# Maxima subtracted by rows made in the same step, and sums over terms that lie next to each other

## The chip, the cores and the metric

The kernel runs as one program on all 8 cores of one Trainium2 chip. Each core works on its own part of the batch (two of sixteen images) and none waits for another. The metric is device time in microseconds of the slowest core. A core has five engines with queues of their own, which run in order and meet only through semaphores: TensorE (PE, with its weight loads PEld), VectorE (DVE), ScalarE (ACT), GpSimd (POOL) and SyncE (SP), which here issues the DMAs.

## The reference

Two convolutions on signs, then four attention layers with two feed-forward blocks, then a mixture of experts; in each, tokens are 1024 of 64 values per image. What the change touches is in the attention. Per head (8 of 32 values), with C = 4 tokens in a block:

```python
kc = kb.mean(3)                      # means of 4 keys
vc = vb.mean(3)
sc = einsum('bhsd,bhnd->bhsn', q, kc) * scale
pc = msoftmax(sc, blk_end <= t)      # compressed attention
oc = pc @ vc
sel_scores = where(not_own, pc, -1)
top_idx = top_k(sel_scores, 1)       # first hit of the maximum
sk, sv = keys, values of blocks [own, top_idx]
of = msoftmax(q . sk) @ sv           # 8 positions
ow = msoftmax(q . kw) @ vw           # window of 2 tokens
o  = g0*oc + g1*of + g2*ow
```

The kernel needs the maximum of each query's scores twice: the exponentials are taken of scores less the maximum, and the block that is picked is the first one whose score less the maximum is not below zero. The subtraction has to be exact to the last bit, so the maximum is split into a high part, rounded to TensorE's fp32r format, and a low part, the rest.

## The kernel before, in words

Attention is a pipeline of 16 groups of heads (`GIS`; 4 heads of one image and layer) of 12 units each. A unit `k` is one head and some of its 8 tiles of 128 queries: four tiles that see half of the blocks (`nk` = 1), or two tiles that see both halves (`nk` = 2, twice). So 192 units, and per head one unit of four tiles and two of two. Each engine's queue is written out by hand as `step(gi, k)`, one step per unit, which does a different stage of four units at a time: unit k (the step's own), `one` = k-1, `two` = k-2, `three` = k-3.

TensorE's step (lines 1164 to 1182), in this order: `scores(k)` (L1088, L1090: queries by blocks); `compressed(two)` (L1139); `gather(three, 0)` (L1160, the selected keys and values); `first_hit(two)` (L1123, L1125); `gather(three, 1)`, only where `three` has four tiles; `scores_t(one)` (blocks by queries: L1102, the mask L1104, and L1109, which subtracts the high parts and adds the low ones, two products per tile); and then "pieces", the projections and outputs of neighbouring groups, as a plan sets them (L1021, L1022 and others).

VectorE's step begins with `unit_max(k)` (L1318), the maximum over the scores. ScalarE's step: the copies of pieces; `max_parts(one)` (L834 for the high parts, then L908 once per tile for the low ones); `keep_compressed(two)`; `keep_selected(three, 0)` (`v_sel`); `pick_first(two)` (L931); `keep_selected(three, 1)`; `probabilities(one)` (L923, the exponentials) and `hot_keys(one)` (L916).

`scores_t(one)` waits for `low_max` of the unit before the step's own, `first_hit(two)` for `hot_ready`.

Beside this, GpSimd makes the weighted values of the group before: `weigh_tile` (L598) writes up to nine terms of 128 values per tile of queries into `v_prod`, term by term, and `weighted_values` (L797) adds them in pairs for the first four tiles. VectorE's `weighted_sum` (L1428) sums over the terms, one or two tiles in each of steps 6 to 11. Behind the last group VectorE also weighs every other tile itself (`weighted_tile`, L1418). `v_prod` has two buffers. GpSimd's `deviation` (L719, L100) serves the layer norms.

## Time and profile before

| what | value |
|---|---|
| median of 3 runs | 1170.58 us (1157.26 to 1191.63) |
| the profiled execution | 1160.91 us; span of its slowest core 1159.2 us |
| spans of the 8 cores | 1146.8 to 1159.2 us |
| busy: TensorE, its weight loads | 1025.2 us (88%), 878.2 us (76%) |
| busy: VectorE, ScalarE, GpSimd | 862.2 us (74%), 801.3 us (69%), 649.6 us (56%) |
| attention steps | 192, from about 58 to 1000 us |

Busy times are of one core. TensorE's products are pipelined and overlap, so a product's own time is longer than the spacing of two. In rows of the timeline neighbouring instructions of one group are merged, and the time in brackets is the idle time of the engine ahead of them, with what ended it. Some records of products are missing.

### The profile page before, as it was taken

What the parts mean: (1) busy time and instruction counts of PE and PEld (TensorE: products, weight loads), DVE (VectorE), ACT (ScalarE), POOL (GpSimd) and SP (SyncE); (2) the same over time, 40 slices, a digit from 0 to 9 for tenths busy, and PEclk for the clock granted to TensorE, in tenths of its full rate; (3) what the DMA queues carried; (4) which work ended last, traced back from release to release, by engine and by line L of the source; (5) the groups of instructions that cost most, each with busy time, mean ns of one, the idle gap of its engine ahead of it and who ended that gap; (6) DMA issues with size and microseconds to landing.
All of it is one profiled execution on the core that took longest, in us unless ns stands there. A gap on an engine that the chain in (4) does not pass through costs nothing. (4 is left out here: it accounts for less than half of the span.)

```text
span 1159.2 us, 22552 instructions; the slowest of 8 cores (1146.8 to 1159.2 us)
## 1 busy us (share of the span) xinstructions
PE 1025.2 (88%) x7452; PEld 878.2 (76%) x7548; DVE 862.2 (74%) x1576; ACT 801.3 (69%) x2522; POOL 649.6 (56%) x801
## 2 busy tenths in 40 slices
PE   4499999999999999799998999999999999708998
PEld 3288888888888888688887888888888888605543
DVE  4343887888778778875787678877887787896754
ACT  3358787878777887576865787788777877405553
POOL 2241485958576757654867557766775767531000
PEclk9679999999999999988998899999999999858999
DMA  3132133203220422022310432032212220000000
GB/s 86 27 85 58 32 73 77 57 16 92 56 48 9 95 71 51 6 48 54 70 33 1 94 79 51 18 85 52 53 33 69 62 71 20 10 0 19 5 5 10
DMA packets 39490, 54.52 MB, mean 47 GB/s; under 512 B 11280, under 2 KB 29136, under 8 KB 39248
## 3 DMA queue, kind: packets, MB, share of 16 engines
q1 hardware_dynamic: 39216, 52.78, 19.1%
q8 instruction: 63, 1.03, 0.4%
q14 instruction: 51, 0.42, 0.1%
q10 hardware_dynamic: 160, 0.30, 0.1%
HBM read 5.85 MB, written 1.05 MB: 6 GB/s over the span
## 5 line engine op out<-in xcount | busy, mean ns | idle before, releaser
L1160 PE MATMUL bank<-kv_part,pick 128*128 128x256 f32 x1536 | 249.4, 299 | 1.5 <-DVE k_selected L1331 0.9
L1428 DVE TENSOR_REDUCE o_tok<-v_prod 128x128 f32<-128x512 f32 (+2 forms) x124 | 185.0, 1512 | 43.6 <-POOL v_prod L797 43.6
L1139 PEld LDWEIGHTS bank<-v_block_mean,prob_t 128*128 128x128 f32 x1536 | 194.1, 195 | 24.6 <-issue 21.6
L1160 PEld LDWEIGHTS bank<-kv_part,pick 128*128 128x128 f32 x1536 | 202.7, 192 | 9.7 <-ACT pick L931 1.1
L1139 PE MATMUL bank<-v_block_mean,prob_t 128*128 128x34 f32 x1536 | 196.3, 273 | 11.0 <-ACT prob_t L923 10.3
L923 ACT ACTIVATE prob_t<-bank 128x512 f32<-128x512 f32 x192 | 114.9, 598 | 95.2 <-PE bank L1109 94.0
L598 POOL TENSOR_TENSOR v_prod<-v_sel,exps 128x512 f32<-128x512 f32 x124 | 134.3, 1083 | 78.0 <-DVE o_tok L1428 54.1
L755 POOL TENSOR_TENSOR v_prod<-tok_queries,tok_keys 128x256 f32<-128x256 f32 (+1 forms) x64 | 107.0, 1681 | 95.7 <-DVE exps L1371 66.2
L1331 DVE TENSOR_TENSOR k_selected<-bank,tok_queries 128x256 f32<-128x256 f32 x256 | 104.1, 419 | 75.5 <-ACT v_sel L834 75.2
L1318 DVE TENSOR_REDUCE c_scores<-bank 128x2 f32<-128x512 f32 (+1 forms) x192 | 131.7, 686 | 23.7 <-PE bank L1090 18.8
L834 ACT ACTIVATE v_sel<-bank 128x256 f32<-128x256 f32 x256 | 97.4, 381 | 55.1 <-PE bank L1160 55.1
L908 ACT ACTIVATE max_part<-c_scores,max_part 128x1 fp32r<-128x1 f32 x512 | 116.2, 286 | 6.2
L931 ACT ACTIVATE pick<-bank 128x512 fp32r<-128x512 f32 x192 | 114.2, 595 | 0.8 <-PE bank L1125 0.6
L916 ACT ACTIVATE hot_t<-bank 128x512 bf16<-128x512 f32 x192 | 113.4, 590 | 0.0
L1109 PE MATMUL bank<-minus_identity,max_part 128*128 128x128 f32 (+1 forms) x512 | 111.6, 320 | 0.0
L1102 PE MATMUL bank<-q_stack,k_stack 128*128 128x256 f32 (+1 forms) x320 | 92.2, 353 | 16.9 <-ACT max_part L908 16.5
L1338 DVE TENSOR_REDUCE f_scores<-k_selected 128x8 f32<-128x256 f32 (+1 forms) x192 | 97.6, 508 | 6.3
L1088 PE MATMUL bank<-k_stack,q_stack 128*128 128x128 f32 (+1 forms) x512 | 94.9, 288 | 5.6 <-DMA q_stack<-q_parts 3.1
L598 POOL TENSOR_TENSOR v_prod<-tok_values_gates,exps 128x128 f32<-128x128 f32 (+1 forms) x124 | 92.9, 749 | 0.0
L1088 PEld LDWEIGHTS bank<-k_stack,q_stack 128*128 128x128 f32 x512 | 79.8, 194 | 15.9 <-issue 7.0
L1109 PE MATMUL bank<-identity_f32r,max_part 128*128 128x128 f32 (+1 forms) x512 | 91.4, 281 | 0.0
L1109 PEld LDWEIGHTS bank<-minus_identity,max_part 128*128 128x128 f32 x512 | 81.6, 200 | 1.8
(283 smaller groups left out, 2176.1 us busy)
## 6 DMA issues: line engine op xcount, KB each, us to landing
q_stack<-q_parts SPq DMA_DIRECT2D x256, 128.0 KB, 2.3
k_stack<-k_part SPq DMA_DIRECT2D x256, 32.0 KB, 1.9
prev_keys<-tok_keys SPq DMA_DIRECT2D x32, 63.5 KB
prev_values<-tok_values_gates SPq DMA_DIRECT2D x32, 63.5 KB
w_in<-attn_w SPq DMA_DIRECT2D x4, 396.0 KB, 3.3
q_parts<-moe_w SPq DMA_DIRECT2D x1, 1024.0 KB, 5.8
conv_w_raw<-conv_w SPq DMA_DIRECT2D x2, 288.0 KB, 4.9
tokens_dram<-tokens SPq DMA_DIRECT2D x2, 256.0 KB, 2.0
```

Of the source, the lines that this page charges most:

```text
L598: return eng.tensor_tensor(out, values, spread(w, DH), ALU.mult)
L755: g_.tensor_tensor(out, q, k, ALU.mult).then_inc(m["local_prod"], 1)
L908: last = nc.scalar.activation(low[:, j, head:head + 1], c_sc[g][:, 0, j, head:head + 1], ACT.Identity, bias=high[:, j, head:head + 1].bitc ...
L916: nc.scalar.activation(hot_t[k % 2][:], ST[:, :], ACT.Relu, bias=1.0, scale=STEEP).then_inc(m["hot_ready"], 1)
L923: nc.scalar.activation(prob_t[k % 2][:], ST[:, :], ACT.Exp, scale=SCALE).then_inc(m["prob_ready"], 1)
L931: nc.scalar.activation(pick[k % 2][:], FI[:, :], ACT.Relu).then_inc(m["pick_ready"], 1)
L1088: mm(ps[:, i * nk * P:(i + 1) * nk * P], qs[:, head, tile_cols(j)], ks[:, head, 0:nk * P], start=i == 0, stop=False)
L1109: last = mm(by_half[:, :, i * P:(i + 1) * P], part[:, j, head:head + 1].to_broadcast([P, P]), ident[:].unsqueeze(1).to_broadcast([P, nk, P ...
L1139: last = mm(PV[:, i * VW:(i + 1) * VW], prob_t[k % 2][:, tile_cols(f * len(tiles) + i)], vc[g][:, f, head, :], start=f == 0, stop=f == nk - 1)
L1160: last = mm(GA[n % 2][:, t * 2 * GD:(t + 1) * 2 * GD], pick[k % 2][:, tile_cols(f * len(tiles) + j - tiles[0])], cols, start=f == 0 and a ...
L1318: v.tensor_reduce(top, sc, X_AXIS, ALU.max).then_inc(m["max_ready"], 1)
L1428: v.tensor_reduce(o_tok[:, j, :], src.rearrange("p c n -> p n c"), X_AXIS, ALU.add).then_inc(m["o_ready"], 1)
```

## The change

The maxima. `minus_ident_r` and the parts per group (`max_part`) go. ScalarE's `max_parts` now serves the step's own unit k, and writes high parts into columns 0 to 3 and low parts into columns 4 to 7 of a 128x128 tile, `max_pair`. TensorE turns it with one product (`transpose_max(k)`) into rows of the first-hit bank `FI`; ScalarE copies them into SBUF (`keep_rows(k)`, 128x128). In the next step `scores_t` uses the rows as the moving operand, and a column of `row_signs` (-1 at row i, +1 at row 4 + i) as weights, so one product per tile subtracts both parts. `first_hit` waits until the rows of the unit after its own are copied out of its bank.

The terms. `v_prod` is laid out value by value with its nine terms side by side (stride of 36 bytes between values), `v_sel` too with its four; the products, pair sums and sums are rewritten for it. The count of instructions of GpSimd stays.

`deviation` is split in two for one of the layer norms: its product by the gain comes ahead of tile 0 of the weighted values, the power ahead of tile 1.

```diff
@@ ScalarE
                 def max_parts(gi, g, k):
-                    high, low = max_part[g]
+                    high, low = (max_pair[k % 2][:, lo:lo + len(tiles)] for lo in (0, MOST))
                     act.wait_ge(m["max_ready"], gi * UNITS + k + 1)
-                    copy(high[:, js, head], c_sc[g][:, 0, js, head]).then_inc(m["high_max"], 1)
+                    copy(high, c_sc[g][:, 0, js, head]).then_inc(m["high_max"], 1)
                     act.wait_ge(m["high_max"], gi * UNITS + k + 1)
...
+                def keep_rows(gi, g, k):
+
+                    act.wait_ge(m["rows_done"], gi * UNITS + k + 1)
+                    copy(max_rows[k % 2][:], FI[:, 0:P]).then_inc(m["rows_copied"], 1)
...
                     one, two, three = (behind(gi, k, lag) for lag in (1, 2, 3))
-                    if one:
-                        max_parts(*one)
                     if two:
                         keep_compressed(*two)
...
                         keep_selected(*three, 1)
+                    if k < UNITS:
+                        max_parts(gi, gi % GROUPS, k)
                     if one:
                         probabilities(*one)
                         hot_keys(*one)
+                    if k < UNITS:
+                        keep_rows(gi, gi % GROUPS, k)
@@ TensorE
                 def scores_t(gi, g, k, follows):
...
-                    pe.wait_ge(m["low_max"], u0 + k + 1)
...
-                    for part, ident in zip(max_part[g], (st.minus_ident_r, st.ident_r)):
-                        for i, j in enumerate(tiles):
-                            last = mm(by_half[:, :, i * P:(i + 1) * P], part[:, j, head:head + 1].to_broadcast([P, P]),
-                                      ident[:].unsqueeze(1).to_broadcast([P, nk, P]), start=False,
-                                      stop=part is max_part[g][1] and i == len(tiles) - 1)
+                    pe.wait_ge(m["rows_copied"], u0 + k + 1)
+                    for i in range(len(tiles)):
+                        last = mm(by_half[:, :, i * P:(i + 1) * P], row_signs[:, i:i + 1].to_broadcast([P, P]),
+                                  max_rows[k % 2][:].unsqueeze(1).to_broadcast([P, nk, P]), start=False, stop=i == len(tiles) - 1)
                     last.then_inc(m["scored_t"], 1)
+
+                def transpose_max(gi, g, k):
+
+                    pe.wait_ge(m["low_max"], gi * UNITS + k + 1)
+                    if gi * UNITS + k >= 2:
+                        pe.wait_ge(m["pick_ready"], gi * UNITS + k - 1)
+                    mm(FI[:, 0:P], max_pair[k % 2][:], st.ident_r[:], start=True, stop=True).then_inc(m["rows_done"], 1)
...
                     pe.wait_ge(m["hot_ready"], u0 + k + 1)
+                    pe.wait_ge(m["rows_copied"], min(u0 + k + 2, GIS * UNITS))
...
                     if one:
                         scores_t(*one, follows(one))
+                    if k < UNITS:
+                        transpose_max(gi, gi % GROUPS, k)
                     for p in at_step(gi, k):
                         piece(p)
@@ the terms
-        v_sel = [sb(f"v_sel{i}", [P, TILES, BLK, GD], F32) for i in range(GROUPS)]
+        v_sel = [sb(f"v_sel{i}", [P, TILES, GD, BLK], F32) for i in range(GROUPS)]
...
-        v_prod = [sb(f"v_prod{i}", [P, 2 * BLK + 1, GD], F32) for i in range(2)]
+        v_prod = [sb(f"v_prod{i}", [P, TERMS * GD], F32) for i in range(2)]
+        v_terms = [t[:].rearrange("p (n c) -> p n c", c=TERMS) for t in v_prod]
...
-            weigh(vp[:, 0:BLK], v_sel[g][:, j].rearrange("p c (h d) -> p c h d", h=GH), fw[:, BLK:, :])
+            eng.tensor_tensor(vp[:, :, :, 0:BLK], v_sel[g][:, j].rearrange("p (h d) c -> p h d c", h=GH),
+                              fw[:, :, BLK:].unsqueeze(2).to_broadcast([P, GH, DH, BLK]), ALU.mult)
...
-                        copy(v_sel[g][:, tiles[0]:tiles[-1] + 1, :, head * DH:(head + 1) * DH], kv_sel[:, :, 1]).then_inc(m["sel_copied"], 1)
+                        copy(v_sel[g][:, tiles[0]:tiles[-1] + 1, head * DH:(head + 1) * DH, :],
+                             kv_sel[:, :, 1].rearrange("p t c d -> p t d c")).then_inc(m["sel_copied"], 1)
...
-                        g_.tensor_tensor(sums, vp[:, 0:both, :], vp[:, BLK:BLK + both, :], ALU.add).then_inc(m["v_prod_ready"], 1)
+                        g_.tensor_tensor(sums, vp[:, :, 0:both], vp[:, :, BLK:BLK + both], ALU.add).then_inc(m["v_prod_ready"], 1)
...
-                    src = v_prod[j % 2][:, terms, :]
-                    v.tensor_reduce(o_tok[:, j, :], src.rearrange("p c n -> p n c"), X_AXIS, ALU.add).then_inc(m["o_ready"], 1)
+                    v.tensor_reduce(o_tok[:, j, :], v_terms[j % 2][:, :, terms], X_AXIS, ALU.add).then_inc(m["o_ready"], 1)
```

How the queues read at one place. TensorE before, from the first-hit product of a step whose own unit has four tiles up to the scores of the next step:

```order
L1125 MATMUL bank<-hot_t,minus_ones 128x256
L1160 MATMUL bank<-kv_part_0,pick 128x256 [waits k_prod_ready,pick_ready]
L1160 MATMUL bank<-kv_part_0,pick 128x256 x3
L1102 MATMUL bank<-q_stack,k_stack 128x256 [waits low_max,hot_ready]
L1102 MATMUL bank<-q_stack,k_stack 128x256
L1104 MATMUL bank<-mask_t_half,identity_bf 128x256
L1109 MATMUL bank<-minus_identity,max_part 128x2x128 x2
L1109 MATMUL bank<-identity_f32r,max_part 128x2x128 x2
L1088 MATMUL bank<-k_stack,q_stack 128x256 [waits max_ready]
```

TensorE in the changed kernel at the same place (its L1181 is L1160 of before, L1116 is L1102, L1118 is L1104, L1123 is L1109, L1103 is L1088, L1146 is L1125):

```order
L1146 MATMUL bank<-hot_t,minus_ones 128x256
L1181 MATMUL bank<-kv_part_0,pick 128x256 [waits k_prod_ready,pick_ready]
L1181 MATMUL bank<-kv_part_0,pick 128x256 x3
L1116 MATMUL bank<-q_stack,k_stack 128x256 [waits hot_ready]
L1116 MATMUL bank<-q_stack,k_stack 128x256
L1118 MATMUL bank<-mask_t_half,identity_bf 128x256
L1123 MATMUL bank<-max_rows,row_signs 128x2x128 [waits rows_copied]
L1123 MATMUL bank<-max_rows,row_signs 128x2x128
L1132 MATMUL bank<-identity_f32r,max_parts 128x128 [waits pick_ready,low_max]
L1103 MATMUL bank<-k_stack,q_stack 128x256 [waits max_ready]
```

The wait for `low_max` has moved from the first product of `scores_t`, where it was for the unit before, to a new product behind it, where it is for the step's own unit; the products on the maxima are two in place of four.

ScalarE before, in such a step, up to the low parts of the next step:

```order
L834 ACTIVATE o_cmp<-bank 128x2x34 [waits cmp_done]
L834 ACTIVATE v_sel<-bank 128x8x32 [waits gathered]
L931 ACTIVATE pick<-bank 128x512 [waits gathered,first_done]
L834 ACTIVATE v_sel<-bank 128x8x32 [waits gathered]
L923 ACTIVATE prob_t<-bank 128x512 [waits cmp_done,scored_t]
L916 ACTIVATE hot_t<-bank 128x512 [waits first_done]
L834 ACTIVATE max_part<-c_scores 128x4 [waits max_ready]
L908 ACTIVATE max_part<-c_scores,max_part 128x1 [waits high_max]
L908 ACTIVATE max_part<-c_scores,max_part 128x1 x3
```

ScalarE in the changed kernel, in the same step (L841 is L834 of before, L944 is L931, L916 is L908, L936 is L923, L929 is L916):

```order
L841 ACTIVATE o_cmp<-bank 128x2x34 [waits cmp_done]
L841 ACTIVATE v_sel<-bank 128x2x128 [waits gathered]
L944 ACTIVATE pick<-bank 128x512 [waits gathered,first_done]
L841 ACTIVATE v_sel<-bank 128x2x128 [waits gathered]
L841 ACTIVATE max_parts<-c_scores 128x4 [waits max_ready]
L916 ACTIVATE max_parts<-c_scores,max_parts 128x1 [waits high_max]
L916 ACTIVATE max_parts<-c_scores,max_parts 128x1 x3
L936 ACTIVATE prob_t<-bank 128x512 [waits cmp_done,scored_t]
L929 ACTIVATE hot_t<-bank 128x512 [waits first_done]
L841 ACTIVATE max_rows<-bank 128x128 [waits rows_done]
```

The high and low parts, five instructions in this step, stand now between the second `v_sel` and the exponentials of the same step; a copy of the rows follows behind `hot_t`.

## Rows read from the trace of the kernel before

**Rows 1.** The page of the slowest core: its span, busy time and share of TensorE.

```profile
span 1159.2 us, 22552 instructions; the slowest of 8 cores (1146.8 to 1159.2 us)
...
PE 1025.2 (88%) x7452; PEld 878.2 (76%) x7548; DVE 862.2 (74%) x1576; ACT 801.3 (69%) x2522; POOL 649.6 (56%) x801
```

**Rows 2.** Table of waits: engine, line, waited for, us in total, times, longest.

```profile
ACT prob_t L923 <- PE bank L1109: 94.0, 181, 2.9
...
DVE o_tok L1428 <- POOL v_prod L797: 43.6, 32, 4.5
...
PE bank L1102 <- ACT max_part L908: 16.5, 39, 1.5
...
PE bank L78 <- DVE h L110: 15.0, 5, 4.7
```

**Rows 3.** Timeline of TensorE, steps A, B, C: start us, us, group.

```profile
540.50 0.27 PE L1125 MATMUL bank<-hot_t,minus_ones 128*128 128x256 bf16 x1
...
541.70 0.40 PE L1109 MATMUL bank<-identity_f32r,max_part 128*128 128x256 f32 x2
541.94 0.41 PE L1021 MATMUL bank<-h_stack,w_tok 128*128 128x512 f32 x1
...
542.41 0.40 PE L1088 MATMUL bank<-k_stack,q_stack 128*128 128x256 f32 x2
...
542.88 1.05 PE L1139 MATMUL bank<-v_block_mean,prob_t 128*128 128x34 f32 x8
...
545.03 0.27 PE L1125 MATMUL bank<-hot_t,minus_ones 128*128 128x256 bf16 x1
...
546.00 0.61 PE L1109 MATMUL bank<-identity_f32r,max_part 128*128 128x128 f32 x4
546.45 0.44 PE L1021 MATMUL bank<-h_stack,w_tok 128*128 128x512 f32 x1
...
549.32 0.39 PE L1123 MATMUL bank<-hot_t,first_hit 128*128 128x512 bf16 x1
...
550.46 0.34 PE L1021 MATMUL bank<-w_tok,h_stack 128*128 128x396 f32 x1
```

**Rows 4.** Timeline of ScalarE in the same steps.

```profile
540.81 0.60 ACT L931 ACTIVATE pick<-bank 128x512 fp32r<-128x512 f32 x1
541.31 0.38 ACT L834 ACTIVATE v_sel<-bank 128x256 f32<-128x256 f32 x1
542.14 0.60 ACT L923 ACTIVATE prob_t<-bank 128x512 f32<-128x512 f32 x1 [0.45 <-PE bank L1109]
...
543.59 0.22 ACT L834 ACTIVATE max_part<-c_scores 128x4 fp32r<-128x4 f32 x1
543.84 0.85 ACT L908 ACTIVATE max_part<-c_scores,max_part 128x1 fp32r<-128x1 f32 x4
...
548.93 0.48 ACT L908 ACTIVATE max_part<-c_scores,max_part 128x1 fp32r<-128x1 f32 x2
```

**Rows 5.** Groups by shape: line, engine, operation, names, shapes, count, busy, mean ns.

```profile
L598 POOL TENSOR_TENSOR v_prod<-v_sel,exps 128x512 f32<-128x512 f32 x124 | 134.3, 1083 | 78.0 <-DVE o_tok L1428 54.1 <-DVE w_scores L1307 23.5
...
L1428 DVE TENSOR_REDUCE o_tok<-v_prod 128x128 f32<-128x512 f32 x47 | 49.7, 1057 | 43.6 <-POOL v_prod L797 43.6
...
L834 ACT ACTIVATE tok_keys<-bank 128x128 f32<-128x128 f32 x128 | 38.3, 300 | 2.5 <-POOL v_prod L755 1.9 <-PE bank L1022 0.5
...
L1428 DVE TENSOR_REDUCE o_tok<-v_prod 128x128 f32<-128x1152 f32 x15 | 33.4, 2226 | 0.0
...
L1307 DVE TENSOR_REDUCE f_scores<-v_prod 128x32 f32<-128x1024 f32 x16 | 18.7, 1167 | 0.0
...
L1381 DVE TENSOR_REDUCE denominators<-exps 128x32 f32<-128x256 f32 x16 | 6.7, 421 | 0.6
```

**Rows 6.** Timeline of TensorE after a long gap.

```profile
492.22 3.68 PE L78 MATMUL bank<-identity_f,h 128*64 128x128 f32 x32 [4.67 <-DVE h L110]
...
496.66 1.76 PE L1139 MATMUL bank<-v_block_mean,prob_t 128*128 128x34 f32 x8
```

More of the change, by code:

```diff
@@ L428, in attention_phase @@
         k_sel = [sb(f"k_selected{i}", [P, BLK, GD], F32) for i in range(2)]
[L430 removed]
+        v_sel = [sb(f"v_sel{i}", [P, TILES, GD, BLK], F32) for i in range(GROUPS)]
         o_cmp = [sb(f"o_cmp{i}", [P, TILES, GH, VW], F32) for i in range(GROUPS)]
         c_sc = [sb(f"c_scores{i}", [P, 2, TILES, GH], F32) for i in range(GROUPS)]
[L433 removed]
+        max_pair = [sb(f"max_parts{i}", [P, P], F32R) for i in range(2)]
+        max_rows = [sb(f"max_rows{i}", [P, P], F32R) for i in range(2)]
+        row_signs = sb("row_signs", [P, MOST], F32R)
         f_sc = [sb(f"f_scores{i}", [P, TILES, GH, 2 * BLK], F32) for i in range(GROUPS)]
```

67 lines of the change are left out of this document (36 added, 31 removed).

## The prediction

> **What bounds the kernel now.** I read the page first: the execution took 1159.2 us and TensorE is busy for 88% of it [rows 1]. Eight cores run the same program, and their spans lie close together, so one core's trace will do. A busy share does not say which wait ends last, so I went to the table of waits. TensorE waits little in the attention stage: 16.5 us for ScalarE's low parts of the maxima (39 times) and 15.0 us for the normalised tokens (5 times) [rows 2]. ScalarE waits 94.0 us for TensorE before its exponentials, 181 times for 192 units, some 0.5 us each. So TensorE paces the steps and ScalarE follows with half a microsecond of slack. VectorE stands off this path except where it waits 43.6 us for GpSimd's products [rows 2].
>
> The reader should then look at three consecutive steps, k = 3, 4 and 5 of one head group, on both engines [rows 3, 4]. I call them A (k divisible by 3: scores of the unit of four tiles), B (k = 1 mod 3) and C (k = 2 mod 3). There are 64 of each. In each, one thing matters: the stretch from the end of the first-hit product to the moment when TensorE begins the work that follows the products on the maxima.
> - A: the last first-hit product starts at 540.50 and lasts 0.27, so it ends at 540.77; the next work, L1021, starts at 541.94. Stretch 1.17 us.
> - B: it ends at 545.03 + 0.27 = 545.30; L1021 starts at 546.45. Stretch 1.15 us.
> - C: it ends at 549.32 + 0.39 = 549.71; L1021 starts at 550.46. Stretch 0.75 us.
>
> TensorE has no gap of note there, since the parts that it subtracts were made long before: ScalarE's L908 of step B stands at 543.84, in front of `o_cmp`, `v_sel` and `pick`, and is used at 546.00 [rows 3, 4].
>
> **The change, part by part: TensorE's products.** Half of the products on the maxima go. In A and C those are two products of 256 columns: from 541.70 to 541.94, 0.24 us. In B they are four of 128 columns: from 546.00 to 546.45, 0.45 us [rows 3]. Over the run 64 x (0.24 + 0.45 + 0.24) = 60 us of TensorE goes. Each unit gains one product of 128 columns. The four from 546.00 follow each other at 0.11 us; one that has to wait can't load its weights ahead, so I take 0.15, together 29 us. If nothing waited, the edit would give back 31 us.
>
> **The new wait.** But the new product `transpose_max(k)` stands ahead of the pieces and of the next step's scores in TensorE's queue, and it needs the low parts of unit k of the same step. ScalarE makes these only after `pick_first`, which needs this step's first-hit product. So a trip over ScalarE is now inside each step, and the products of `scores_t` are all that TensorE has to do beside it. Its length, from the end of the first-hit product:
> - hand-over 0.04 (540.77 to 540.81, `pick` starts); `pick` holds ScalarE for 0.50 (540.81 to 541.31) [rows 4].
> - only in A, a second `v_sel`: 0.38 long; I take 0.28, since a following operation starts about 0.1 before the end of the one ahead, as after `pick`.
> - `max_parts`: 0.25 from the copy to the first L908 (543.59 to 543.84), then 0.85 for four tiles (A) or 0.48 for two (B, C) [rows 4].
> - back to TensorE and through the product: 0.1 (my estimate, between the hand-over above and twice it) plus 0.15.
>
> Sum: A 0.04 + 0.50 + 0.28 + 0.25 + 0.85 + 0.25 = 2.17 us; B and C 0.04 + 0.50 + 0.25 + 0.48 + 0.25 = 1.52 us. Against the stretches above the steps grow by 1.00, 0.37 and 0.77 us, 2.14 us per head and **64 x 2.14 = 137 us** in all. The removed products do not enter: they lay in a stretch that is now set by ScalarE.
>
> **What is given back.** The 16.5 us for the low parts [rows 2] go, as scores now use rows that were copied a step earlier. Of the 15.0 us for the normalised tokens I take 12: they hang on a chain of VectorE and GpSimd, and slower steps leave it more time; the split of `deviation` lets GpSimd reach tile 0's products before it waits. Sum 28.5 us.
>
> **ScalarE.** One copy of 128x128 out of a bank per unit: a like copy takes 0.30 us [rows 5], 58 us of busy time at most. It follows `hot_keys` and is needed in the next step by `first_hit` and `scores_t`, over 2 us on. In A the exponentials start when the last small operation allows: 540.77 + 0.04 + 0.50 + 0.28 + 0.25 + 0.76 = 542.60 (0.76 of the 0.85 for the four, with the overlap above), where they started at 542.14, and end 0.60 later at 543.20 [rows 4]. TensorE's next step begins at 540.77 + 2.17 = 542.94 and reaches the product on the probabilities after its scores, 0.47 us later (542.41 to 542.88) [rows 3], at 543.41. So the copy costs nothing; without that cover it would cost up to 0.3 us per step, 58 us.
>
> **Terms innermost.** VectorE's sum over 512 values 512 bytes apart takes 1057 ns and over 1152 values 2226 ns: 1.83 ns per further value. A contiguous sum takes 1167 ns for 1024 values and 421 for 256 (in groups of 8): 0.97 ns per further value and 0.17 us fixed [rows 5]. So the sums of 512 come to 0.67 us and those of 1152 to 1.29, 0.39 and 0.94 us less. In the attention steps this is not on the path: it hides behind TensorE and makes `unit_max` earlier, which ScalarE now needs sooner. In the tail, where VectorE sums eight tiles in a row, it is: four of `weighted_tile`'s sums and four of `weighted_sum`'s, saving 0.39 to 0.94 each, some 5 us; VectorE's own products with a step of 36 bytes may take back as much. I take 4 us.
>
> GpSimd's products now write with a step of 36 bytes in place of contiguous rows. The trace has no such write. Its 124 products of 512 take 1083 ns [rows 5]; the lower bound is no change, the upper the factor of VectorE's strided read, 1.83/0.97 = 1.9. I take the lower, since GpSimd at 2.1 ns per value is slower than either of VectorE's rates, and keep 1.9 for the range. The same goes for `v_sel`, whose read from the bank now jumps 128 bytes per value: 0 to 0.2 us per copy.
>
> The Trainium skill speaks against this part: "SBUF — State Buffer", section Specifications (TRN2), says that SBUF is read and written in lines of 16 bytes, and that each step to another line costs extra. The strided sums agree with it, 1.83 against 0.97 ns per value. By that rule the products that now write at 36 bytes would slow down too; by the row of today's contiguous products they would not.
>
> **The sum.** 137 - 28.5 - 4 = +104.5 us. The profiled execution's own time is 1160.9 us, so 1265 us. The median of the runs shown is 1170.6, 10 us more, with a lowest of 1157.3; I stay with the profile's base. About 2% (23 us) can be told from no change.
>
> **Rivals.**
> - *The products' saving is kept (faster).* If ScalarE's parts came before TensorE has done its remaining products, the new product would not wait: -31 - 16.5 - 4 gives 1109 us. It turns to a gain where the trip is shorter than today's stretches, 1.17, 1.15 and 0.75 us. For it speaks that ScalarE is idle there (0.45 us before 542.14 [rows 4]); against it that `pick` and the parts of two tiles alone take 0.50 + 0.25 + 0.48 = 1.23 us.
> - *Only the A steps stall.* Were the overlap of ScalarE's small operations better when nothing stands behind them, B and C would come out even and A would cost 0.8 us: 51 - 28.5 - 4 = +19, 1180 us.
> - *The strided writes cost as much as the strided reads.* GpSimd's products per tile would grow by up to 1 us or more; in the steps where VectorE waits for them (32 times now) the maximum comes late, ScalarE waits in `max_parts` and TensorE behind it. With 1 us in 32 to 64 steps: 1297 to 1329, say 1305 us.
> - *TensorE's clock falls.* After the gap of 4.67 us before 492.22 the eight products on the probabilities take 1.76 us [rows 6] in place of 1.05 [rows 3]: that is the level of 1.2 GHz. Gaps of 0.4 to 1 us in each step would be new. If half of the attention steps ran at that level, each with some 3 us of dense products more, it would be 1265 + 96 x 3 = 1550 us.
>
> **How the numbers follow.** Forecast 0.64, saving kept 0.10, only A stalls 0.10 (six of these ten hundredths within 2%), strided writes 0.12, clock 0.04. Another 0.02 of the forecast's case I put within 2%. So faster 0.10, within 2% 0.08, slower 0.82. The range leaves out the first rival and the clock, and of the second its lower part: 1195 to 1315.
>
> **What would show it.** In the new trace: `transpose_max`'s product waits for ScalarE's last low part by 0.3 to 1.1 us in nearly each step, the largest wait of TensorE; its busy share falls to about 80%; the exponentials follow the low parts without a gap; sums of 1152 at about 1.3 us; GpSimd's products of 512 at 1.08 or up to 2. Wrong, if that wait is under 20 us in total, or if TensorE's waits name something else.

## The result, and the profile after

The changed kernel takes 1230.3 us in the median of four runs (1229.1 to 1233.4), the kernel before beside it 1164.9 in the median of four (1157.3 to 1191.6). In some executions the cores of one die show a lower granted clock than the others and the time is some per cent longer; ratios leave such executions out, so they can differ from the ratio of two medians. The ratio is 1.062, with an interval of 1.059 to 1.065: slower by 6%. The prediction was 1265 us, with a range of 1195 to 1315.

The page of the slowest core, its span and TensorE's busy time, answers to [rows 1]:

```profile
span 1229.4 us, 22109 instructions; the slowest of 8 cores (1221.2 to 1229.4 us)
...
PE 1004.0 (82%) x7132; PEld 853.9 (69%) x7228; DVE 803.5 (65%) x1579; ACT 832.4 (68%) x2713; POOL 644.0 (52%) x801
```

The table of waits (engine, line, waited for, us in total, times, longest us) answers to [rows 2]:

```profile
PE bank L1132 <- ACT max_parts L916: 144.2, 191, 3.4
...
ACT max_parts L841 <- DVE c_scores L1342: 14.1, 22, 2.8
...
PE bank L78 <- DVE h L110: 2.7, 5, 0.8
...
PE bank L1160 <- ACT prob_t L936: 1.0, 2, 0.8
...
ACT prob_t L936 <- PE bank L1123: 0.9, 2, 0.7
```

L1132 is the turning product. It waits in 191 of the 192 units, 144.2 us in all. Beside it TensorE's other waits are small, and ScalarE's wait for the scores has gone from 94.0 us to 0.9 (the last row): before, ScalarE followed TensorE; now TensorE follows ScalarE.

The timeline of TensorE in steps A, B and C, for [rows 3] (first-hit product, turning product, and what stands behind it; the bracket is the idle time ahead):

```profile
577.98 0.27 PE L1146 MATMUL bank<-hot_t,minus_ones 128*128 128x256 bf16 x1
...
580.20 0.33 PE L1132 MATMUL bank<-identity_f32r,max_parts 128*128 128x128 f32 x1 [0.86 <-ACT max_parts L916]
580.36 0.45 PE L1036 MATMUL bank<-h_stack,w_tok 128*128 128x512 f32 x1
...
583.31 0.27 PE L1146 MATMUL bank<-hot_t,minus_ones 128*128 128x256 bf16 x1
...
584.88 0.33 PE L1132 MATMUL bank<-identity_f32r,max_parts 128*128 128x128 f32 x1 [0.44 <-ACT max_parts L916]
585.04 0.45 PE L1036 MATMUL bank<-h_stack,w_tok 128*128 128x512 f32 x1
...
587.76 0.39 PE L1144 MATMUL bank<-hot_t,first_hit 128*128 128x512 bf16 x1
...
590.02 0.33 PE L1132 MATMUL bank<-identity_f32r,max_parts 128*128 128x128 f32 x1 [1.28 <-ACT max_parts L916]
590.19 0.39 PE L1036 MATMUL bank<-w_tok,h_stack 128*128 128x396 f32 x1
```

And ScalarE in step A, for [rows 4], with two rows of step C at the end:

```profile
578.29 0.60 ACT L944 ACTIVATE pick<-bank 128x512 fp32r<-128x512 f32 x1
578.78 0.38 ACT L841 ACTIVATE v_sel<-bank 128x256 f32<-128x256 f32 x1
579.06 0.20 ACT L841 ACTIVATE max_parts<-c_scores 128x4 fp32r<-128x4 f32 x1
579.29 0.85 ACT L916 ACTIVATE max_parts<-c_scores,max_parts 128x1 fp32r<-128x1 f32 x4
580.05 0.58 ACT L936 ACTIVATE prob_t<-bank 128x512 f32<-128x512 f32 x1
...
581.00 0.27 ACT L841 ACTIVATE max_rows<-bank 128x128 fp32r<-128x128 f32 x1
...
588.24 0.59 ACT L944 ACTIVATE pick<-bank 128x512 fp32r<-128x512 f32 x1
589.25 0.20 ACT L841 ACTIVATE max_parts<-c_scores 128x2 fp32r<-128x2 f32 x1 [0.42 <-DVE c_scores L1342]
```

The reader should follow step A across both. The first-hit product ends at 577.98 + 0.27 = 578.25, `pick` starts at 578.29, a second `v_sel` at 578.78, the parts at 579.06, the last low part ends at 580.14, the turning product starts at 580.20, and L1036 behind it at 580.36. The trip is 580.36 - 578.25 = 2.11 us. In B it is 585.04 - 583.58 = 1.46 us. In these two ScalarE has no gap in the whole trip. In C it is 590.19 - (587.76 + 0.39) = 2.04 us: there ScalarE stood idle for 0.42 us between `pick` and the parts, until VectorE had the maximum.

The groups by shape, for [rows 5]; VectorE first, then GpSimd:

```profile
L1451 DVE TENSOR_REDUCE o_tok<-v_prod 128x128 f32<-128x512 f32 x47 | 32.1, 682 | 29.8 <-POOL v_prod L804 29.7
L1451 DVE TENSOR_REDUCE o_tok<-v_prod 128x128 f32<-128x1152 f32 x15 | 20.2, 1348 | 0.7 <-POOL v_prod L602 0.4
...
L602 DVE TENSOR_TENSOR v_prod<-o_cmp,exps 128x128 f32<-128x128 f32 x4 | 2.1, 538 | 0.0
L602 DVE TENSOR_TENSOR v_prod<-tok_values_gates,exps 128x512 f32<-128x512 f32 x2 | 2.1, 1060 | 0.0
```

```profile
L605 POOL TENSOR_TENSOR v_prod<-v_sel,exps 128x512 f32<-128x512 f32 x124 | 130.6, 1053 | 100.6 <-DVE o_tok L1451 82.9 <-DVE w_scores L1331 17.5
...
L602 POOL TENSOR_TENSOR v_prod<-tok_values_gates,exps 128x512 f32<-128x512 f32 x30 | 33.9, 1130 | 0.0
```

To see where the time went I cut each trace at the attention stage: from the first product of `scores` to the end of the last gather. "Idle" is the time in which TensorE neither multiplies nor loads weights; the turning product's wait is taken from the tables of waits.

| | before | after | difference |
|---|---|---|---|
| attention stage, us | 941.8 | 1016.8 | +75.0 |
| TensorE busy in it | 883.2 | 860.4 | -22.8 |
| TensorE idle in it | 55.2 | 155.8 | +100.6 |
| of it, wait of the turning product | none | 144.2 | +144.2 |
| of it, all else | 55.2 | 11.6 | -43.6 |
| TensorE loading weights alone | 3.4 | 0.6 | -2.8 |
| outside the stage | 217.4 | 212.6 | -4.8 |

The two traces lack records of the same 96 first-hit products, so the differences stand. (On core 1, which has these records in both, the idle time is 49.3 us before and 149.8 after, 100.5 more as well.) The new stall costs 144.2, less 22.8 for products that are gone; and 43.6 us of older gaps have closed.

### The profile page after: what moved, and what is told of

Same layout as the page of the kernel before. It is cut to its first block and busy times, and to the rows that moved or that the text cites. A ratio compares the mean times of both kernels' runs of the same rounds, so it can differ in the third digit from the quotient of the medians.

```text
span 1229.4 us, 22109 instructions; the slowest of 8 cores (1221.2 to 1229.4 us)
## 1 busy us (share of the span) xinstructions
PE 1004.0 (82%) x7132; PEld 853.9 (69%) x7228; DVE 803.5 (65%) x1579; ACT 832.4 (68%) x2713; POOL 644.0 (52%) x801
## 3 DMA queue, kind: packets, MB, share of 16 engines
HBM read 5.85 MB, written 1.05 MB: 6 GB/s over the span
## 5 line engine op out<-in xcount | busy, mean ns | idle before, releaser
L1181 PE MATMUL bank<-kv_part,pick 128*128 128x256 f32 x1536 | 252.1, 301 | 0.7 <-ACT pick L944 0.7
L1181 PEld LDWEIGHTS bank<-kv_part,pick 128*128 128x128 f32 x1536 | 204.9, 194 | 9.2 <-ACT pick L944 1.4
L1160 PEld LDWEIGHTS bank<-v_block_mean,prob_t 128*128 128x128 f32 x1536 | 196.3, 195 | 3.9 <-issue 2.3
L1160 PE MATMUL bank<-v_block_mean,prob_t 128*128 128x34 f32 x1536 | 192.1, 271 | 1.7 <-ACT prob_t L936 1.0
L605 POOL TENSOR_TENSOR v_prod<-v_sel,exps 128x512 f32<-128x512 f32 x124 | 130.6, 1053 | 100.6 <-DVE o_tok L1451 82.9
L1132 PE MATMUL bank<-identity_f32r,max_parts 128*128 128x128 f32 x192 | 63.5, 330 | 144.2 <-ACT max_parts L916 144.2
L841 ACT ACTIVATE v_sel<-bank 128x256 f32<-128x256 f32 x256 | 98.1, 383 | 115.3 <-PE bank L1181 114.6
L1132 PEld LDWEIGHTS bank<-identity_f32r,max_parts 128*128 128x128 f32 x192 | 36.1, 188 | 179.7 <-ACT max_parts L916 179.6
L1451 DVE TENSOR_REDUCE o_tok<-v_prod 128x128 f32<-128x512 f32 (+2 forms) x124 | 115.3, 944 | 30.5 <-POOL v_prod L804 29.7
L841 ACT ACTIVATE o_cmp<-bank 128x68 f32<-128x68 f32 (+1 forms) x192 | 49.9, 260 | 106.1 <-PE bank L1160 103.9
L916 ACT ACTIVATE max_parts<-c_scores,max_parts 128x1 fp32r<-128x1 f32 x512 | 115.9, 285 | 6.2
L944 ACT ACTIVATE pick<-bank 128x512 fp32r<-128x512 f32 x192 | 114.5, 596 | 1.3 <-PE bank L1146 1.1
L929 ACT ACTIVATE hot_t<-bank 128x512 bf16<-128x512 f32 x192 | 111.6, 581 | 0.0
L936 ACT ACTIVATE prob_t<-bank 128x512 f32<-128x512 f32 x192 | 110.3, 575 | 0.9 <-PE bank L1123 0.9
L1123 PE MATMUL bank<-max_rows,row_signs 128*128 128x128 f32 (+1 forms) x512 | 110.8, 318 | 0.0
L602 POOL TENSOR_TENSOR v_prod<-tok_values_gates,exps 128x128 f32<-128x128 f32 (+1 forms) x124 | 99.4, 802 | 0.0
L1116 PE MATMUL bank<-q_stack,k_stack 128*128 128x256 f32 (+1 forms) x320 | 95.5, 364 | 0.0
L1103 PE MATMUL bank<-k_stack,q_stack 128*128 128x128 f32 (+1 forms) x512 | 93.6, 285 | 0.0
```

Source lines behind the costliest of these rows:

```text
L605: eng.tensor_tensor(vp[:, :, :, 0:BLK], v_sel[g][:, j].rearrange("p (h d) c -> p h d c", h=GH), fw[:, :, BLK:].unsqueeze(2).to_broadcast([ ...
L841: copy = lambda out, in_, **kw: nc.scalar.activation(out, in_, ACT.Copy, **kw)
L916: last = nc.scalar.activation(low[:, i:i + 1], c_sc[g][:, 0, j, head:head + 1], ACT.Identity, bias=high[:, i:i + 1].bitcast(F32), scale=-1.0)
L929: nc.scalar.activation(hot_t[k % 2][:], ST[:, :], ACT.Relu, bias=1.0, scale=STEEP).then_inc(m["hot_ready"], 1)
L936: nc.scalar.activation(prob_t[k % 2][:], ST[:, :], ACT.Exp, scale=SCALE).then_inc(m["prob_ready"], 1)
L944: nc.scalar.activation(pick[k % 2][:], FI[:, :], ACT.Relu).then_inc(m["pick_ready"], 1)
```

## The experiments

All ran on the chip beside the kernel before, with three rounds (five for e7). "After" is the changed kernel, 1.062 of before.

### Is TensorE's work in the stalled stretch free? (e4)

The products on the rows are made once more, with weights that are all zero, so nothing is added to the scores:

```diff
                     pe.wait_ge(m["rows_copied"], u0 + k + 1)
+                    for i in range(len(tiles)):
+                        mm(by_half[:, :, i * P:(i + 1) * P], zero_signs[:, 0:1].to_broadcast([P, P]),
+                           max_rows[k % 2][:].unsqueeze(1).to_broadcast([P, nk, P]), start=False, stop=False)
                     for i in range(len(tiles)):
```

> The changed kernel with its products on the rows of the maxima issued once more with weights of zero (512 products, about 60 us of TensorE's time, nothing added to the result). Theory (the stretch behind the first hit is set by ScalarE, so TensorE's work in it is free): the wait of the turning product shrinks by some 50 us and the time stays within 1228 to 1245 us. Rival (TensorE's work counts in full): 1285 to 1295 us.

Measured: ratio 1.062 (1.056 to 1.067), the same as after; the median of the four times is 1236.9 us, and the profiled execution took 1228.1, where that of the changed kernel took 1231.1. Its table of waits shows where the work went:

```profile
PE bank L1136 <- ACT max_parts L917: 83.9, 129, 2.9
```

The wait of the turning product fell from 144.2 to 83.9 us, and the time did not move. So 60 us of TensorE work in this stretch is free, and it follows that as long as the stall stands, the 60 us that the change removes there is worth nothing.

### Is it the place in TensorE's queue? (e8, e2)

e8 puts one piece ahead of the turning product:

```diff
-                    if k < UNITS:
-                        transpose_max(gi, gi % GROUPS, k)
-                    for p in at_step(gi, k):
+                    pieces = at_step(gi, k)
+                    for p in pieces[:1]:
+                        piece(p)
+                    if k < UNITS:
+                        transpose_max(gi, gi % GROUPS, k)
+                    for p in pieces[1:]:
                         piece(p)
```

> The changed kernel with the turning product behind the first of the step's pieces, so that these fill the wait where there are any. Theory (the new wait blocks work that stands behind it in TensorE's queue): the wait of 143 us falls to 60 to 90 us and the time to 1170 to 1205 us. Rival (the step is as long as ScalarE's queue makes it): 1220 us or more.

Measured: 1173.3 us, ratio 1.012 (1.010 to 1.014), as the theory said. The same row now reads:

```profile
PE bank L1132 <- ACT max_parts L916: 69.2, 113, 1.9
```

Moving one product past a piece takes 57 us off the changed kernel's 1230. The parts are made where they were; only what TensorE does in the meantime differs.

e2 puts it behind the scores of the next step, and its copy at the head of ScalarE's step:

```diff
@@ TensorE
                         scores(gi, gi % GROUPS, k)
+                    if one:
+                        transpose_max(*one)
                     if two:
                         compressed(*two)
...
-                    if k < UNITS:
-                        transpose_max(gi, gi % GROUPS, k)
@@ ScalarE
+                    if one:
+                        keep_rows(*one)
                     if two:
                         keep_compressed(*two)
...
-                    if k < UNITS:
-                        keep_rows(gi, gi % GROUPS, k)
```

> The changed kernel with the turning product and the copy of its rows moved into the next step (product behind the next scores, copy at the head of ScalarE's step), the parts left where they are, ahead of the exponentials. Theory A (only the in-order wait of the turning product costs): that wait goes and the time falls to 1110 to 1150 us. Theory B (the parts also hold up the exponentials: 0.8 us in steps of four tiles, 0.5 in the others): the wait of some 140 us moves from the turning product to the products on the probabilities, 100 us or more there, time 1200 to 1245 us.

Measured: 1159.7 us, ratio 1.000 (0.998 to 1.001). The stall is gone, and no gain has come: neither theory named this. In the table of waits the gaps have moved to the product on the probabilities (L1160) and the first hit (L1144):

```profile
PEld bank L1160 <- issue: 41.6, 125, 1.0
...
PE bank L1160 <- ACT prob_t L936: 23.2, 97, 0.8
PEld bank L1144 <- issue: 23.2, 47, 3.0
...
PE bank L1132 <- ACT max_parts L916: 5.5, 13, 0.5
```

TensorE is busy for 863.4 us in the attention stage, 20 less than before, and idle for 74.9, 20 more. The saving is real and is 20 us, not 60, since 192 turning products come in; and the gaps at the two products above, which wait for ScalarE's work, take it all back. e3 below prices the parts ahead of the exponentials; what the additional copy costs was not measured by itself.

### What do the parts ahead of the exponentials cost by themselves? (e3)

The kernel before, with nothing changed but ScalarE's order:

```diff
-                    if one:
-                        max_parts(*one)
...
                         keep_selected(*three, 1)
+                    if k < UNITS:
+                        max_parts(gi, gi % GROUPS, k)
                     if one:
                         probabilities(*one)
```

> The kernel before with ScalarE's parts moved alone: made for the step's own unit, between the selected values and the exponentials; TensorE's products, layouts and everything else as before. Theory A (the place of the parts on ScalarE costs only through the turning product): no more than the 16.5 us of waits for the parts go, 1130 to 1160 us. Theory B (parts ahead of the exponentials hold these up): TensorE waits for probabilities, 60 to 100 us in place of 10; time 1190 to 1240 us.

Measured: 1180.7 us, ratio 1.020 (1.016 to 1.023), between the two theories and nearer to B. The wait for the probabilities is the one that grows:

```profile
PEld bank L1139 <- issue: 68.0, 109, 1.3
PE bank L1139 <- ACT prob_t L923: 45.3, 83, 1.1
```

Before, the second row stood at 10.3 us. So this order alone costs 2%, with the 16.5 us of waits for the parts already taken off: none are left in its table. In the changed kernel this cost isn't seen beside the stall: TensorE's steps are longer, and L1160 waits 1.0 us in all.

### Can the parts come earlier? (e1, e6)

e1 has ScalarE make the parts right behind `keep_compressed`, ahead of `v_sel` and `pick`:

```diff
                     if two:
                         keep_compressed(*two)
+                    if k < UNITS:
+                        max_parts(gi, gi % GROUPS, k)
...
-                    if k < UNITS:
-                        max_parts(gi, gi % GROUPS, k)
                     if one:
                         probabilities(*one)
```

> The changed kernel with one move on ScalarE: the parts of unit k's maximum are made right behind the compressed outputs, ahead of the selected values and of the first hit's pick. Theory (the wait is the trip over ScalarE behind the first hit): the parts start some 1.9 us into the step and are there before TensorE asks for them at about 3.5 us, so the 144 us that the turning product waited fall under 40 us; pick and selected values start up to 0.7 us later, which has slack; time 1125 to 1160 us. Rival (ScalarE simply has too much to do per step, wherever the parts stand): another wait takes the place, 1200 us or more.

Measured: 1239.3 us, ratio 1.070 (1.066 to 1.074). The theory missed in its wait and in its time, and the rival's time came out:

```profile
PE bank L1132 <- ACT pick L944: 111.1, 149, 3.8
...
ACT max_parts L841 <- DVE c_scores L1342: 107.6, 101, 4.1
```

The turning product writes the bank that `pick` reads, so it can't start before `pick` ends, however early the parts are. And the parts wait for VectorE's maximum, with `pick` queued behind them. The time hides something, though: against the changed kernel TensorE is idle for 37 us less in the attention stage (119.2 for 155.8) and busy for 34 us more (894.5 for 860.4) with the same products, as the granted clock stands at 1.2 GHz for 136 us of it in place of 51. Had it not, e1 would have been the faster of the two by some 30 us (my estimate from these numbers). The last section returns to this.

e6 joins e1 and e2:

> ScalarE's parts early in their own step, behind the compressed outputs, as in the run with the parts early; the turning product one step later, as in the run with the late turn. Theory A (the parts early failed because the turning product also waits until the pick has read its bank): with the turn in the next step that wait is gone, 1120 to 1150 us. Theory B (the parts early failed because ScalarE waits at them for VectorE's maximum, 102 us, and holds up selected values, pick and exponentials): the time stays above 1180 us.

Measured: 1211.0 us, ratio 1.045 (1.042 to 1.049), the time of theory B. ScalarE's wait for the maximum stays:

```profile
ACT max_parts L841 <- DVE c_scores L1342: 127.6, 106, 3.3
```

So ahead of `pick`, in the step of their own scores, the parts stand before the maximum is there. But theory B's reason is not shown by its time. TensorE is idle for 75.3 us in the attention stage, as in e2 (74.9); what e6 takes more than e2 is busy time, 909.9 us for 863.4, with the granted clock at 1.2 GHz for 153 us in place of 58.

### Can they come later? (e5, e10, e12)

In all three the parts leave the exponentials' way, and the turning product stands in the next step. e5 has the parts at the head of ScalarE's next step, behind the pieces' copies, as before the change, and the turning product behind `compressed`:

```diff
@@ ScalarE
+                    if one:
+                        max_parts(*one)
                     if two:
                         keep_compressed(*two)
+                    if one:
+                        keep_rows(*one)
...
-                    if k < UNITS:
-                        max_parts(gi, gi % GROUPS, k)
...
-                    if k < UNITS:
-                        keep_rows(gi, gi % GROUPS, k)
@@ TensorE
                         compressed(*two)
+                    if one:
+                        transpose_max(*one)
                     if three:
                         gather(*three, 0)
...
-                    if k < UNITS:
-                        transpose_max(gi, gi % GROUPS, k)
```

> ScalarE's parts of the maximum back at the head of the next step, where the kernel before has them; the turning product stands behind the compressed products of that step, the copy of its rows behind the compressed outputs, and the products on the rows use them at the end of the same step. Everything else as in the changed kernel. Theory (both the turning product and the exponentials must not stand behind this step's parts): neither wait remains, and the net of the products counts, about 31 us: 1120 to 1140 us. Rival (the fewer products do not count, since TensorE is no longer what paces a step): 1150 to 1170 us.

Measured: 1307.4 us, ratio 1.128 (1.126 to 1.130), with e12 the slowest of all, where 1120 to 1140 had been expected:

```profile
DVE k_selected L1355 <- ACT v_sel L841: 280.8, 185, 4.4
...
PE bank L1132 <- ACT max_parts L916: 140.1, 134, 2.2
```

The parts now stand behind up to eight copies of pieces, while gather, first hit and `scores_t` stand behind the turning product. e10 takes the copies of pieces out of that way: the turning product and its copy stay where e5 has them, and the parts are the last thing of ScalarE's step, behind the hot keys.

```diff
@@ ScalarE
                     if one:
                         probabilities(*one)
                         hot_keys(*one)
+                    if k < UNITS:
+                        max_parts(gi, gi % GROUPS, k)
```

> The changed kernel with three places moved: ScalarE makes the parts of unit k as the last thing of step k, behind the hot keys, so nothing is ahead of its exponentials; the turning product stands behind the compressed products of step k+1, and its copy behind that of the compressed values. Theory A (the loss is the trip that stands in TensorE's queue, not the product or its copy): the parts are ready a whole stretch before the turning product asks, its wait is under 25 us in all, the time is 1135 to 1160 us. Theory B (the parts and the copy take ScalarE's time wherever they stand, and the first-hit bank is still needed twice a step): a wait of over 60 us at the turning product or at the first hit, 1180 us or more.

Measured: 1188.1 us, ratio 1.026 (1.024 to 1.028). The wait that theory A named is small, and the time is that of theory B:

```profile
PE bank L1144 <- issue: 35.7, 59, 1.5
...
PE bank L1132 <- ACT max_parts L916: 11.9, 40, 0.3
```

The first hit (L1144) now waits 35.7 us, where e2 has 7.8 in that row and 7.8 in that of L1146: it needs the bank that the turning product filled a moment ago, and that ScalarE has yet to copy. That accounts for some 20 of the 28 us by which e10 lies over e2. The granted clock stood at 1.2 GHz for 80 us of the attention stage in place of 58, which is up to 11 us more.

e12 has e10's parts and e2's place for the turning product and its copy:

> As e2 (the turning product behind the next unit's scores, its copy at the head of ScalarE's step, ahead of the compressed values), but ScalarE makes the parts last in its step, behind the hot keys, instead of ahead of the exponentials. Against e10 the turning product and its copy stand earlier, ahead of the compressed products. Theory A (in e10 TensorE lost 38 us ahead of the first hit because the copy of the rows came late, and in e2 it lost 65 us, the loader counted, for the probabilities that stood behind the parts): both waits are mostly gone here, the first hit's under 12 us, the time is 1130 to 1150 us. Theory B (ScalarE, with the copy in it, is now what the steps wait for wherever it stands): the waits go to another product, the time is 1160 to 1190 us.

Measured: 1304.2 us, ratio 1.127 (1.125 to 1.130). Both theories missed by over 100 us. The timeline of TensorE shows the circle that had been overlooked:

```profile
580.31 0.74 PE L1123 MATMUL bank<-max_rows,row_signs 128*128 128x128 f32 x4
...
582.83 0.33 PE L1132 MATMUL bank<-identity_f32r,max_parts 128*128 128x128 f32 x1 [0.65 <-ACT max_parts L916]
```

From the end of the products on the rows (580.31 + 0.74 = 581.05) ScalarE makes the probabilities, the hot keys and the parts before the turning product can start, at 582.83: 1.78 us, of which 0.65 is uncovered. In e10 it is the same 1.78 us, from 584.89 + 0.48 = 585.37 to 587.15, but there the products on the probabilities lie in it as well, 1.05 us, and the turning product has no gap ahead:

```profile
584.89 0.48 PE L1123 MATMUL bank<-max_rows,row_signs 128*128 128x256 f32 x2
...
586.15 1.05 PE L1160 MATMUL bank<-v_block_mean,prob_t 128*128 128x34 f32 x8 [0.15 <-ACT prob_t L936]
587.15 0.33 PE L1132 MATMUL bank<-identity_f32r,max_parts 128*128 128x128 f32 x1
```

The same trip, one block of TensorE's work less to cover it, and 10% on the time. Not all of that is the wait: over e10 the attention stage is 119 us longer, of which 81 are idle time of TensorE and 42 busy time (925.2 us for 882.8), with the granted clock at 1.2 GHz for 192 us in place of 80.

### The layout by itself, and with the rest (e7, e9)

e7 is the kernel before with only the terms innermost (`v_sel`, `v_prod`, the weighing and the sums):

> The kernel before with the layout of the terms alone (products, pair sums, sums, selected values), maxima as before. Theory (the sums lie beside TensorE's work in the attention steps and on the path in the tail only, where VectorE's own products with a step of 36 bytes take most of it back, tail of the changed kernel 0.7 us shorter): VectorE's busy time falls by about 60 us and the time by 0 to 6 us. Rival (VectorE's lateness reached TensorE): 10 to 25 us faster.

Measured over five rounds: 1148.8 us, ratio 0.991 (0.989 to 0.994): 10 us faster, where the rival begins. The waits of TensorE named above did not shrink (17.1 us for the parts, 15.0 for the tokens), so where in the kernel before the 10 us lie is not shown; the mean granted clock of all cores is 0.959 for 0.956, which makes some 3 us of it (my estimate). e9 is the reverse, the changed kernel with the old layout:

> The changed kernel with the order of the terms (v_sel, v_prod, the weighing and its sums) of before, all else as changed. Theory A (VectorE's sums are partly on the way here too, and the two halves of the change add up): as much slower than the changed kernel as the layout alone made the kernel before faster, 10 us, so 1236 to 1245 us, with VectorE's sums of 512 back at 1.06 us. Theory B (the turning product paces the steps, so a shorter VectorE is hidden behind it): 1226 to 1234 us, the changed kernel's own time.

Measured: 1256.0 us, ratio 1.084 (1.082 to 1.087), against 1.062 for after. So the change is +8.4% by its order and its turning product (and the split of `deviation`, which no run takes alone), and the layout takes 2.2% of that back, more than the 0.9% that it is worth alone and more than either theory said. VectorE's slack is smaller here: the row

```profile
ACT max_parts L838 <- DVE c_scores L1338: 22.1, 29, 3.1
```

stands at 14.1 us in the changed kernel: maxima that came later for the parts, by 8 us in all. The turning product's wait shows 6 of these, 150.5 us for 144.2. The rest lies elsewhere. Of the 25.0 us between the two profiled cores 7.5 are outside the attention stage; and inside it the granted clock stood at 1.2 GHz for 79 us in place of 51, up to 14 us. So part of what the layout seems to give here is the clock.

### A version that beats both (e11)

The layout alone, and ScalarE's parts ahead of the copies of the pieces:

```diff
-                    for p in at_step(gi, k - 1):
-                        piece(p)
                     one, two, three = (behind(gi, k, lag) for lag in (1, 2, 3))
                     if one:
                         max_parts(*one)
+                    for p in at_step(gi, k - 1):
+                        piece(p)
                     if two:
                         keep_compressed(*two)
```

> The kernel before with the new order of the terms, and ScalarE's parts ahead of the copies of the pieces instead of behind them. Theory A (TensorE's wait for max_part, 17.1 us with the layout alone, comes from the copies ahead of the parts): that wait falls under 8 us, the time is 1138 to 1147 us. Theory B (the parts then wait for VectorE's maximum with the copies queued behind them, as in e6): the wait of max_part for c_scores rises over 20 us, 1152 us or more.

Measured: 1135.6 us, ratio 0.980 (0.978 to 0.983). In e7 and then in e11, the table of waits has for the products behind the parts (L1106):

```profile
PEld bank L1106 <- issue: 34.2, 61, 1.7
...
PE bank L1106 <- ACT max_part L912: 17.1, 42, 1.5
```

```profile
ACT max_part L837 <- DVE c_scores L1322: 3.5, 3, 2.8
...
PEld bank L1106 <- issue: 2.0, 4, 1.2
...
PE bank L1106 <- ACT max_part L912: 0.8, 1, 0.8
```

The wait is gone and the maximum is in time, since here ScalarE asks for it one step later than in e1. The copies of the pieces, which now come later, hold nobody up by as much.

## Why the prediction was right, and where it was off

**The mechanism.** Right, and shown, with one wait left out. The trip over ScalarE measured 2.11 us in A and 1.46 us in B, for 2.17 and 1.52 predicted; in A hand-over, `pick` and `v_sel` were 0.04, 0.49 and 0.28 as in the sum, and the product's start-up and hand-over 0.22 for 0.25. In C it measured 2.04 for 1.52, since the parts waited for VectorE's maximum, which is no term of the sum. On core 1, whose trace has all first-hit products, 46 of the 64 C steps take 1.5 us and 16 take 1.9 or 2.0; in the table of waits this is the 14.1 us of `max_parts`. e8 shows that the place of the turning product in the queue is what costs.

**"The removed products do not enter".** Right: e4 adds 60 us of products in the same stretch at no cost.

**Growth, 137 us.** Right to a few us, partly by luck. Over the steps of core 1 the trips add up to 340 us, where the sum gives 64 x (2.17 + 1.52 + 1.52) = 333: most are a little shorter than the sum, the late maxima make up for it. The stretches before, without the gaps in them, add up to 206 us, where the three steps that were read give 64 x (1.17 + 1.15 + 0.75) = 196. That is 134 us of growth. Counted by the new wait and TensorE's busy time in the whole stage it is 144.2 - 22.8 = 121 us on core 6, 143.8 - 17.1 = 127 on core 1; the difference between the two ways to count is not assigned.

**Given back, 28.5 us.** This term was mis-sized: it is 43.6 us, and more where the growth is counted by trips. The prediction counted two waits by name, L1102's 16.5 us and 12 of the 15.0 for the tokens. Both went, the second by 12.3. That was the slower steps' doing and not the split of `deviation`: e2 has the split and no stall, and still waits 12.3 us there. But TensorE had 55.2 us of idle time in the attention stage, part of it in gaps of less than a microsecond at lines that the prediction did not count (10.3 us at L1139 among them), and a stall in every step took in nearly all of it: 11.6 us are left. The stage was to grow by 137 - 28.5 = 108.5 us and grew by 75.0 (80.4 on core 1). By the count of waits and busy time the two terms, 16 and 15 us, are 31 of these 33.5; by that of trips nearly all of it is the time given back. TensorE's busy share fell to 82%, where about 80% was predicted.

**The copy of the rows costs nothing.** Right for the changed kernel: the copy at 581.00 in step A is done well ahead of its users, and TensorE waits 1.0 us for the probabilities. e10 is the case without that cover: 35.7 us at the first hit. The bound in the prediction, 58 us, holds it.

**VectorE's sums.** 682 and 1348 ns for 512 and 1152 values, where 0.67 and 1.29 us were predicted. That they hide behind TensorE in the attention steps is not what the runs bear out: e7 is 10 us faster by the layout in the kernel before, and e9 is 26 us slower without it. Of the second, 6 us are shown as maxima that come sooner and up to 14 us are the clock.

**The tail, -4 us.** Outside the attention stage 4.8 us went, so the number is met, but in part by luck: 2.3 of it is a wait of the expert stage for `weights_to_rows` (29.9 before, 27.6 now) that the change does not touch. VectorE's own products in the new layout took back 1.4 us (12 instructions: 7.6 us before, 9.0 now).

**GpSimd's products.** As taken: 1053 ns for 1083 in the large ones, whose four terms are written side by side, and 1130 for 1080 in those that write one value per 36 bytes (436 for 403 in those of 128). The rival with 1.9 times was far off.

**The rivals.** "Saving kept", 1109 us, priced the products at a gain of 31 us. e2 has its condition, a turning product that waits for almost nothing (5.5 us), and stays at 1160: the net saving of the products is 20 us, and TensorE's idle time grows by as much. Its price left out the cost of the new order on ScalarE, which e3 puts at 2%. "Only A stalls" fails: 191 waits. "The clock falls" did not come in the changed kernel (mean granted clock 0.949 on the slowest core, 0.951 before), but see below.

## What to carry to other kernels

When a small product is inserted into a queue and needs something that another engine makes in the same step, measure the trip from the last thing the other engine needs to the product, and lay beside it the work that the waiting engine has to do in between; moving the product past one block of work can be worth more than all products it saves. Before pricing what a new stall gives back, add up all idle time of the stage, not only the largest waits. When two versions are compared, read the engine's idle time and its busy time apart: where the same products take more busy time, the clock was lower, and the waits do not explain the difference. And where an operation is wanted earlier on an engine, first see what it queues behind and what it would itself wait for: the best version here moves the parts ahead of copies that can wait, and no further.

## What was not expected of the hardware

A stall of about the same size had two prices. After has 144.2 us of waits at L1132, e12 145.9 us at the same line, and e12 takes 74 us more. These rows are the attention stages of core 6, of the changed kernel and of e12 (window, its length, busy time of TensorE, its weight loads, VectorE, ScalarE and GpSimd, granted clock, DMA share and GB/s):

```profile
56.36:1073.13 1016.77, 860.38 (x6354) 769.45 (x6450) 678.73 (x1340) 751.71 (x2568) 609.26 (x726) 0.98 0.21 49
```

```profile
54.61:1144.12 1089.51, 925.18 (x6449) 813.00 (x6450) 677.23 (x1340) 778.47 (x2564) 610.97 (x726) 0.91 0.19 46
```

The same table for the slowest core of each run, with the time that the granted clock stood at the level of 1.2 GHz:

| attention stage, us | length | TensorE idle | TensorE busy | at 1.2 GHz |
|---|---|---|---|---|
| before | 941.8 | 55.2 | 883.2 | 48 |
| after | 1016.8 | 155.8 | 860.4 | 51 |
| e2 | 945.6 | 74.9 | 863.4 | 58 |
| e10 | 970.4 | 82.8 | 882.8 | 80 |
| e1 | 1019.0 | 119.2 | 894.5 | 136 |
| e6 | 991.2 | 75.3 | 909.9 | 153 |
| e5 | 1090.8 | 175.8 | 913.2 | 177 |
| e12 | 1089.5 | 163.4 | 925.2 | 192 |

The traces of before, after, e1, e2 and e5 lack 96 records of first-hit products on these cores, some 5 us that count there as idle and not as busy. In after a product of the gather (L1181) takes 282 ns in the median where the clock stands high and 415 where it stands low. At half the clock at most half of the time is lost, so up to (192 - 51) / 2 = 70 us of e12's 74, and TensorE's busy time is 65 us longer. So nearly all of what e12 costs beyond after is the clock, and so are most of the 51 us by which e6 lies over e2. What makes one pattern of gaps lower the clock and another not, these runs do not tell: after has a gap in nearly every step too, and e6 has less than half of its idle time.

Writes with a step of 36 bytes cost the two engines differently. VectorE's products went from 446 to 538 ns (128 values) and from 682 to 1060 (512), while those that write four values side by side stayed (684 and 685). GpSimd's went from 1080 to 1130. The Trainium skill, "SBUF — State Buffer", section Specifications (TRN2), says that memory is organised in lines of 16 bytes and that each step to a new line costs extra. VectorE's rows for single values agree. Its row for four values side by side shows no cost, though with 36 bytes from one group to the next most groups of four lie across two lines. GpSimd, slower per value on either layout, shows 5%.
